# Mixture-of-experts output kept as running sums in the output tensor, instead of gathered and combined after the last block

## The chip, the cores and the metric

One core of a Trainium2 chip runs the whole kernel. The metric is the device time of one execution in microseconds (us), lower is better. Engine names: PE is TensorE (PEld its weight loads), DVE is VectorE, ACT is ScalarE, POOL is GpSimd, SP is SyncE; SPq, ACTq and POOLq are the queues from which an engine issues transfers.

## The reference, cut to what matters

```
x = x + gnn(layernorm(x))                 # 1250 nodes x 512, two graph convolutions
xn = layernorm(x)
logits = xn @ wg                          # 16 experts
top_vals, top_idx = top_k(logits, 2);  top_w = softmax(top_vals)
for e in range(16):
    h = silu(xn @ w0[e]) * (xn @ w1[e])   # 512 -> 1024
    out = out + dense_w[..., e:e+1] * (h @ wo[e])   # 1024 -> 512, weight 0 where e is not chosen
x = x + out
```

The change touches only the last part: each of the 1250 rows gets two expert rows, weighted and added to x.

## The kernel before

The kernel runs in stages: the graph part (a dense count matrix is built, two layers follow), then layer norm and router logits per tile of 128 nodes, then the routing, then the experts. Nodes lie in NT = 10 tiles of P = 128 (the last is shorter); `xt` holds x after the graph part, `xn2` its layer norm. SP stores each normed tile to `xn_rows` in DRAM.

**Routing.** DVE takes the two largest logits, ranks the tokens within each expert and gives each (token, choice) a slot: an expert's tokens fill one block of SLOTS = 224 slots (128 plus SB = 96). One-hot matrices on PE turn this about into `idx_all`: for every slot of every block its token. Then DVE works out `block_expert` (counted in `blocks_ready`), the widths of the blocks (`tokens_known`) and, after the first weights, the row numbers and weights for the end (`weight`, `sloti`, counted in `rows_known`). Blocks are ordered by their number of tokens, smallest first; with this input there are 16, and PE does blocks of at most 128 tokens with only the first part of the down projection (`n_parts` 1).

**One expert block.** Six pieces of weights of 1 MB (W0A, W1A, W0B, W1B for the two up matrices, WOA and WOB for the down matrix) come through SP. Each is rounded by ACT (`round_weights`, L658) and its remainder taken by DVE (`rest_weights`, L1021), since products are made of split numbers. PE does four pairs of up products (`g_ps`, `u_ps`), turns the next block's gathered rows (`turn_rows`), and does the down products into PSUM banks 6 and 7 (`yb_ps`). ACT makes silu (L696) and rounds the hidden rows (L701), DVE multiplies (`gated`, L1145) and takes remainders (`rest_hidden`, L1151). PE starts pair p only when `h_done` says that DVE has done pair p - 2. POOL fetches the rows of block b + 1 with two indirect transfers once PE has turned those of block b (`fetch`).

**The end of a block and of the kernel.** ACT copies bank 6 and DVE copies bank 7 to `ysb` (L706, L1177); ACT then waits for both copies and issues two stores to `y_rows` in DRAM (`store_rows`). After the second-last block POOL gathers for each tile the row of the earlier of its two slots (`low`, ten transfers, added in the last block by `add_low`), after the last one that of the later slot (`ygath`, ten transfers, L538). DVE adds each (L1186), SP stores each tile to `out`, and waits for these stores.

**Queues.** Every engine runs its instructions in the order written. SP waits, in order, for `blocks_ready` and `rows_known` before the first load of WOA and WOB:

```
            sp.wait_ge(rows_known, 1)
            ...
                for piece in (WOA, WOB):
                    sp.wait_ge(rested[piece], b + 1)
```

Near the start SP also fills `y_rows` from a zero row (5376 KB), for which DVE waits before the first layer's weights.

Of the kernel before, what the change touches and what calls it, by code (L numbers as in the profile page):

```python
# [22 lines left out]
I32 = mybir.dt.int32  # L23
# [13 lines left out]
def gnn_moe_kernel(nc, x, src, dst, W1, b1, W2, b2, wg, w0, w1, wo, out):  # L37
# [38 lines left out]
    xn_rows = nc.dram_tensor("xn_rows", [N, D], F32).ap()  # L76
    y_rows = nc.dram_tensor("y_rows", [BMAX * SLOTS, D], F32).ap()

    with ExitStack() as ctx:
        def sb(name, shape, dt=F32):  # L80
            return ctx.enter_context(nc.sbuf_tensor(name, shape, dt))
# [37 lines left out]
        zero_row = at("zero_row", 81408, [P, D])  # L119
# [58 lines left out]
        grow = at("grow", 95744, [P, 2, D])  # L178
        ysb = at("ysb", 99840, [P, 2, D])
        low = at("low", 146432, [P, NT, D])  # L180
        ygath = at("ygath", 0, [P, NT, D])
# [32 lines left out]
        weight = sb("weight", [P, 2, NT])  # L214
        rt = sb("rt", [P, 10, X])
        slotf = sb("slotf", [P, 2, NT])
        sloti = sb("sloti", [P, 2, NT], I32)
# [11 lines left out]
        idx_all = sb("idx_all", [P, 2, NIDX], I32)  # L229
        credit = sb("credit", [P, 16])  # L230
        table_load = sb("table_load", [P, 1])
        held = sb("held", [P, 3])
        idx_now = sb("idx_now", [P, 2], I32)
        ps = ctx.enter_context(nc.psum_tensor("ps", [P, 8, 512], F32))
# [3 lines left out]
        zero_set = sem("zero_set")  # L238
        y_zeroed = sem("y_zeroed")
# [53 lines left out]
        place_ready, slots_ps, rows_known = sem("place_ready"), sem("slots_ps"), sem("rows_known")  # L293
# [16 lines left out]
        st_ya, st_yb = sem("st_ya"), sem("st_yb")  # L310
        low_got, low_added = sem("low_got"), sem("low_added")
        high_got = [sem(f"high_got{t}") for t in range(NT)]
        comb = sem("comb")
        st_out = sem("st_out")
# [28 lines left out]
        def _(sp):  # L343
            sp.wait_ge(edge_pad, 1)
            for q, e in ((2, dst), (0, src)):
# [3 lines left out]
                if EREST:  # L349
# [9 lines left out]

            sp.wait_ge(zero_set, 1)  # L360
            sp.dma_start(y_rows[(X - 1) * SLOTS:BMAX * SLOTS, :].rearrange("(p j) d -> p j d", p=SLOTS // 2),
                         zero_row[0:SLOTS // 2, :].unsqueeze(1).broadcast_to([SLOTS // 2, 2 * (BMAX - X + 1), D])).then_inc(y_zeroed, 16)

# [26 lines left out]
            for t in range(NT):  # L390
                sp.wait_ge(xn_done, t + 1)
                n = P if t < NT - 1 else LAST
                sp.dma_start(xn_rows[t * P:t * P + n, :], xn2[0:n, t % 2, :]).then_inc(st_xn[t % 2], 16)
# [21 lines left out]
            for t in range(NT):  # L415
                sp.wait_ge(comb, t + 1)
                n = P if t < NT - 1 else LAST
                sp.dma_start(out[t * P:t * P + n, :], xt[0:n, t, :]).then_inc(st_out, 16)
            sp.wait_ge(st_out, 16 * NT)

        @block.gpsimd
        def _(pool):
# [51 lines left out]
            g.iota(tok[:, :], pattern=[[P, NT]], base=0, channel_multiplier=1,  # L474
# [5 lines left out]
            g.tensor_tensor(tok[:, :], tok[:, :], valid[:, :], ALU.mult).then_inc(consts, 1)  # L480

# [18 lines left out]

            def fetch(b):
                pool.wait_ge(g_trans, b + 1)
                g.tensor_copy(idx_now[:, 0:1], idx_all[:, 0, bass.ds(b, 1)]).then_inc(idx_ready, 1)  # L503
                g.tensor_copy(idx_now[0:SB, 1:2], idx_all[0:SB, 1, bass.ds(b, 1)]).then_inc(idx_ready, 1)
                pool.wait_ge(idx_ready, b * 2 + 2)
                hold(0)
                g.indirect_dma_start(out=grow[:, 0, :], out_offset=None, in_=xn_rows,
                                     in_offset=bass.IndirectOffsetOnAxis(ap=idx_now[:, 0:1], axis=0)).then_inc(gath_a, 16)
                g.indirect_dma_start(out=grow[0:SB, 1, :], out_offset=None, in_=xn_rows,
                                     in_offset=bass.IndirectOffsetOnAxis(ap=idx_now[0:SB, 1:2], axis=0)).then_inc(gath_b, 16)  # L510
# [3 lines left out]
            pool.wait_ge(st_xn[1], 16 * (NT // 2))  # L514
            fetch(0)
# [5 lines left out]
            pool.wait_ge(rows_known, 1)  # L521
            for piece in (W0A, W1A, W0B):
                pool.wait_ge(rested[piece], last_block + 1)
            pool.wait_ge(st_ya, last_block * 16 + 16)
            pool.wait_ge(st_yb, last_block * 16 + 16)
            hold(1)
            for t in range(NT):
                n = P if t < NT - 1 else LAST
                g.indirect_dma_start(out=low[0:n, t, :], out_offset=None, in_=y_rows,
                                     in_offset=bass.IndirectOffsetOnAxis(ap=sloti[0:n, 0, t:t + 1], axis=0)).then_inc(low_got, 16)  # L530

            pool.wait_ge(u_ps, last_block * PAIRS + PAIRS)
            pool.wait_ge(st_ya, last_block * 16 + 32)
            pool.wait_ge(st_yb, last_block * 16 + 32)
            hold(2)
            for t in range(NT):
                n = P if t < NT - 1 else LAST
                g.indirect_dma_start(out=ygath[0:n, t, :], out_offset=None, in_=y_rows,  # L538
                                     in_offset=bass.IndirectOffsetOnAxis(ap=sloti[0:n, 1, t:t + 1], axis=0)).then_inc(high_got[t], 16)

        @block.scalar
        def _(act):
# [160 lines left out]
            def store_rows(b):  # L703
                act.wait_ge(yb_ps, b + 2)
                act.wait_ge(st_ya, b * 16 + 16)
                s.activation(ysb[:, 0, :], ps[:, 6, :], ACT.Copy).then_inc(yb_done, 1)  # L706
                act.wait_ge(yb_done, b * 2 + 4)
                act.dma_start(y_rows[bass.ds(b * SLOTS, P), :], ysb[:, 0, :]).then_inc(st_ya, 16)
                act.dma_start(y_rows[bass.ds(b * SLOTS + P, SB), :], ysb[0:SB, 1, :]).then_inc(st_yb, 16)

            def expert(b, last):
# [19 lines left out]
                store_rows(b)  # L731
# [5 lines left out]
            expert(last_block, True)  # L737

        @block.vector
        def _(v):  # L740
# [10 lines left out]
            V.memset(zero_row[:, :], 0.0).then_inc(zero_set, 1)  # L751
            V.memset(st6[:, :, :], 0.0).then_inc(h_done, 2)

            for j, (free, n) in enumerate(((any_free, 1), (any_taken, 1), (g_trans, 1), (yb_done, 2), (st_ya, 16), (st_yb, 16),
                                            (y_done, 1), (wo_used, 1), (yb_ps, 1), (rested[WOA], 1), (rested[WOB], 1), (z_ps, 1), (z_done, 2), (y_ps, 1))):
                V.memset(credit[:, j:j + 1], 0.0).then_inc(free, n)
# [158 lines left out]
            v.wait_ge(y_zeroed, 16)  # L915
# [133 lines left out]
            then(V.tensor_tensor(tops[:, 6, :], tops[:, 5, :], tops[:, 3, :], ALU.mult))  # L1049

# [35 lines left out]
            V.tensor_copy(idx_all[:, 0, :], ps[:, 7, 0:NIDX])  # L1086
            V.tensor_copy(idx_all[0:SB, 1, :], ps[0:SB, 1, 0:NIDX]).then_inc(slots_ready, 1)
            then(V.tensor_tensor(rt[:, 5, :], rt[:, 4, :], rt[:, 2, :], ALU.add))
            bt, bt2 = btab[:, :, :], btab2[:, :, :]
# [40 lines left out]
            then(V.tensor_tensor(part[:, 0, 0, :], slotf[:, 0, :], slotf[:, 1, :], ALU.is_lt))  # L1130
            then(V.tensor_scalar(part[:, 0, 1, :], part[:, 0, 0, :], -1.0, 1.0, ALU.mult, ALU.add))
            V.tensor_tensor(part[:, 1, 0, :], slotf[:, 0, :], slotf[:, 1, :], ALU.min)
            V.tensor_tensor(part[:, 1, 1, :], slotf[:, 0, :], slotf[:, 1, :], ALU.max)
            for k in range(2):
                V.tensor_tensor(part[:, 2, 0, :], tops[:, 5, :], part[:, 0, k, :], ALU.mult)
                then(V.tensor_tensor(part[:, 2, 1, :], tops[:, 6, :], part[:, 0, 1 - k, :], ALU.mult))
                then(V.tensor_tensor(weight[:, k, :], part[:, 2, 0, :], part[:, 2, 1, :], ALU.add))
            V.tensor_copy(sloti[:, :, :], part[:, 1, :, :]).then_inc(rows_known, 1)
# [15 lines left out]
            def add_low():  # L1154
                for t in range(NT):
                    n = P if t < NT - 1 else LAST
                    v.wait_ge(low_got, 16 * NT)
                    V.scalar_tensor_tensor(xt[0:n, t, :], low[0:n, t, :], weight[0:n, 0, t:t + 1], xt[0:n, t, :], ALU.mult,
                                           ALU.add).then_inc(low_added, 1)

            def expert(b, last):
# [7 lines left out]
                if last:  # L1169
                    add_low()  # L1170
                else:
# [343 lines left out]
```

## Time and profile before

| what | us |
|---|---|
| median of 3 runs | 947.84 (944.73 to 949.84) |
| the profiled execution | 947.51 |
| span of its trace | 945.7 |
| PE busy | 841.9 (89%) |
| DVE busy | 652.3 (69%) |
| ACT busy | 423.3 (45%) |
| POOL busy | 154.3 (16%) |

What lies between the span and the time of the same execution, 1.81 us, is outside the trace. A busy share is a mean over stages with different limits, so the stages are looked at one by one: in the timeline a line gives the start, the duration, the engine, the line of the kernel and the operation, and in brackets how long the engine had been idle before and what ended that. Where a line stands for several instructions (x2), its duration is from the first start to the last end.

### The profile page before, as it was taken

The numbers are of one execution on the slowest core, as the hardware profiler recorded it, in microseconds if no ns is written. First come the engines' busy times: TensorE is split into PE (matmuls) and PEld (weight loads), VectorE is DVE, ScalarE is ACT, GpSimd is POOL, SyncE is SP. The second block draws the span as 40 slices with busy tenths as digits, with TensorE's granted clock in tenths as the row PEclk, the third lists the DMA queues.
The fourth block names the chain that finished last, engine by engine and source line by source line (L and its number), as shares of the span: only waits on it lengthen the run. The fifth ranks groups of instructions, "written<-read, shape, count | busy, mean of one in ns | idle before, by whom it ended". The sixth has DMA issues, their size and how long they took to land.

```text
span 945.7 us, 17208 instructions
## 1 busy us (share of the span) xinstructions
PE 841.9 (89%) x6323; PEld 688.4 (73%) x6340; DVE 652.3 (69%) x1267; ACT 423.3 (45%) x604; POOL 154.3 (16%) x154
## 2 busy tenths in 40 slices
PE   1668998999999999996388999999999999999990
PEld 0445887777777777785277788888899888898870
DVE  7999446665566666777868887666776666766653
ACT  1552322433443444113247776555575555664510
POOL 2001101000000000331202222222220222211434
PEclk9987999999999999996589999999999999999995
DMA  7300020001111100532079998778677778677237
GB/s 238 126 1 1 2 89 1 33 12 44 44 44 44 44 0 0 201 102 94 28 281 386 326 324 279 263 255 296 233 244 246 249 253 279 222 242 246 67 95 236
DMA packets 76580, 145.95 MB, mean 154 GB/s; under 512 B 6352, under 2 KB 10780, under 8 KB 76548
## 3 DMA queue, kind: packets, MB, share of 16 engines
q1 hardware_dynamic: 68404, 125.28, 38.8%
q0 software_dynamic: 4048, 12.92, 4.4%
q10 hardware_dynamic: 4096, 7.34, 2.1%
q8 instruction: 18, 0.29, 0.1%
q14 instruction: 14, 0.11, 0.0%
HBM read 127.56 MB, written 17.97 MB: 154 GB/s over the span
## 4 chain that ended last, share of the span: by engine, by line
PE 73%; DVE 16%; issue 4%; DMA 2%; ACT 2%; POOL 1%; ACTq 0%; SPq 0%; DVEq 0%; POOLq 0%
PE ps L1456 10%; PE ps L1343 7%; PE ps L1463 7%; PE ps L1461 7%; PE ps L1332 7%; PE ps L1478 5%; PE ps L1479 5%; DVE slots L849 5%; PE ps L1482 5%; PE ps L1251 5%; PE ps L1389 4%; PE ps L1329 4%; PE ps L1346 3%; DVE oh_lo L797 3%; DVE w_l L1021 1%
## 5 line engine op out<-in xcount | busy, mean ns | idle before, releaser
L1021 DVE TENSOR_TENSOR w_l<-raw,w_r 128x2048 bf16<-128x2048 f32 x96 | 217.8, 2283 | 11.7 <-ACT w_r L658 11.6
L658 ACT ACTIVATE w_r<-raw 128x2048 fp32r<-128x2048 f32 x96 | 181.3, 1907 | 8.7 <-DMA raw<-in_L_ffn_wo 8.7
L1456 PE MATMUL ps<-xT_r,w_r 128*128 128x224 f32 x1024 | 148.3, 288 | 10.9 <-DVE h_f L1145 6.8
L1461 PE MATMUL ps<-xT_l,w_r 128*128 128x0 bf16 x1024 | 156.1, 232 | 0.0
L1463 PE MATMUL ps<-xT_r,w_l 128*128 128x0 bf16 x1024 | 154.8, 233 | 0.0
L1456 PEld LDWEIGHTS ps<-xT_r,w_r 128*128 128x128 f32 x1024 | 127.2, 194 | 10.2 <-DVE h_f L1145 7.4
L1478 PE MATMUL ps<-w_r,hT_r 128*128 128x512 f32 x232 | 101.4, 437 | 1.8 <-DVE hT_l L1151 1.7
L1461 PEld LDWEIGHTS ps<-xT_l,w_r 128*128 128x128 bf16 x1024 | 96.9, 98 | 3.1
L1463 PEld LDWEIGHTS ps<-xT_r,w_l 128*128 128x128 bf16 x1024 | 97.9, 97 | 0.1
L1145 DVE TENSOR_TENSOR h_f<-ps,sil 128x448 f32<-128x448 f32 x64 | 39.9, 623 | 83.4 <-PE ps L1463 76.8
L1479 PE MATMUL ps<-w_r,hT_l 128*128 128x512 f32 x232 | 91.2, 393 | 0.0
L503 POOL COPY idx_now<-idx_all 128x1 int32 (+1 forms) x17 | 23.9, 1408 | 342.3 <-PE ps L1432 318.5
L1343 PE MATMUL ps<-W_r,z_r 128*128 128x512 f32 x160 | 75.2, 470 | 2.9 <-DVE z_l L946 2.9
L641 ACT ACTIVATE z_f<-ps,b_now 128x256 f32<-128x256 f32 x80 | 37.7, 472 | 88.4 <-PE ps L1332 88.2
L1332 PE MATMUL ps<-agg_l,W_b 128*128 128x256 bf16 x320 | 75.0, 275 | 0.0
L1295 PE MATMUL ps<-slots,oh_lo 128*128 128x320 f16 x240 | 47.8, 360 | 30.4 <-DVE slots L849 28.5
L1332 PE MATMUL ps<-agg_b,W_l 128*128 128x256 bf16 x320 | 74.2, 273 | 0.0
L954 DVE TENSOR_TENSOR yacc<-ps,yacc 128x512 f32<-128x512 f32 x80 | 54.5, 688 | 20.7 <-PE ps L1346 20.3
L696 ACT ACTIVATE sil<-ps 128x448 f32<-128x448 f32 x64 | 34.6, 541 | 71.1 <-PE ps L1463 61.5
L1343 PE MATMUL ps<-W_r,z_l 128*128 128x512 f32 x160 | 63.6, 397 | 0.0
L471 POOL TENSOR_TENSOR pow_out<-pow_in,minus_half 128x9 f32<-128x9 f32 (+1 forms) x11 | 18.7, 1696 | 264.3 <-DVE pow_in L1001 261.2
L1482 PE MATMUL ps<-w_l,hT_r 128*128 128x512 bf16 x232 | 61.3, 382 | 0.0
(264 smaller groups left out, 1473.9 us busy)
## 6 DMA issues: line engine op xcount, KB each, us to landing
raw<-in_L_ffn_w SPq DMA_DIRECT2D x64, 1024.0 KB, 7.0
raw<-in_L_ffn_wo SPq DMA_DIRECT2D x32, 1024.0 KB, 5.2
raw<-in_L_gnn_W SPq DMA_DIRECT2D x16, 512.0 KB, 3.7
y_rows<-zero_row SPq DMA_DIRECT2D x1, 5376.0 KB, 19.3
y_rows<-ysb ACTq DMA_DIRECT2D x16, 256.0 KB, 5.4
y_rows<-ysb ACTq DMA_DIRECT2D x16, 192.0 KB, 5.3
x_in<-in_x SPq DMA_DIRECT2D x1, 2304.0 KB
x_re<-in_x SPq DMA_DIRECT2D x9, 256.0 KB, 2.7
```

Source lines behind the costliest of these rows:

```text
L658: s.activation(w_r[:, m, half, :], raw[piece][:, :], ACT.Copy).then_inc(rounded[piece], 1)
L954: V.tensor_tensor(yacc[:, t, :], ps[:, t % 4, :], yacc[:, t, :], ALU.add).then_inc(y_done, 1)
L1021: V.tensor_tensor(w_l[:, m, half, :], raw[piece][:, :], w_r[:, m, half, :].bitcast(F32), ALU.subtract).then_inc(rested[piece], 1)
L1295: T.matmul(into, oh_lo[:, bass.ds(firsts[w % FETCH] + i, 1), :].rearrange("p o n -> p (o n)"), slots[:, w % SETS, i, :], start=i == 0, sto ...
L1332: last = T.matmul(ps[:, 4 + (c * HQ + h) % 4, 0:ZC], w[:, k, cols], a[:, k, nodes], start=False, stop=k == KT - 1 and w is W1_l)
L1343: T.matmul(ps[:, t % 4, :], z[:, c % 2, h, a * P:(a + 1) * P], W2_r[:, h, :], start=h == 0 and z is z_r, stop=False)
L1456: T.matmul(into(j), w_r[:, mat, half, lo:lo + P], xT_r[:, k, :], start=j == 0 and k == 0, stop=False)
L1461: T.matmul(into(j).shape_from_register(wide), w_top[:, mat, half, 2 * lo + 1:2 * (lo + P):2], xT_l[:, k, :].shape_from_register(wide), sta ...
L1463: last = T.matmul(into(j).shape_from_register(wide), w_l[:, mat, half, lo:lo + P], xT_top[:, k, 1:2 * SLOTS:2].shape_from_register(every_o ...
L1478: T.matmul(ps[0:n, bank, :], hT_r[:, m, lo:lo + n], w_r[:, 2, half, cols], start=m == 0, stop=False)
L1479: T.matmul(ps[0:n, bank, :], hT_l[:, m, lo:lo + n], w_r[:, 2, half, cols], start=False, stop=False)
L1482: last = T.matmul(ps[0:n, bank, :], hT_top[:, m, 2 * lo + 1:2 * (lo + n):2], w_l[:, 2, half, cols], start=False, stop=m == MT - 1)
```

## The change

The kernel no longer has `y_rows`, `ysb`, `low`, `ygath`, `weight` and `sloti`. `out` itself holds x plus what the blocks so far have added.

- SP stores every tile of `xt` to `out` beside its normed tile. `xn_rows` gets 16 more columns, in which SP stores each token's 16 gate weights (two transfers, `st_gates`); POOL waits for them before the first fetch.
- Each block's rows are now: POOL gathers the current sums of the block's tokens from `out` (`fetch_sums`), DVE computes sum + share * product straight from PSUM for both parts (two instructions), POOL scatters them to `out` (`put_sums`, unused slots are out of bounds and skipped). ACT stores nothing.
- POOL's order for block b: the share column of block b + 1, the rows of block b + 2, the two scatters of block b, then, when these have landed, the two gathers of sums for block b + 1.
- SP waits for `tokens_known` and `st_gates` where it waited for `rows_known`; the zero fill and DVE's wait for it are gone. DVE makes the gate weights and a second table of indices in the routing. The kernel ends with the last block's scatters, for which ACT waits.

```diff
+                sp.dma_start(out[t * P:t * P + n, :], xt[0:n, t, :]).then_inc(st_x2, 16)
...
+            sp.wait_ge(gates_ready, 1)
+            gates = gate[:, 1, :].rearrange("p (t e) -> p t e", e=X)
+            sp.dma_start(xn_rows[0:(NT - 1) * P, D:D + X].rearrange("(t p) e -> p t e", p=P), gates[:, 0:NT - 1, :]).then_inc(st_gates, 16)
+            sp.dma_start(xn_rows[(NT - 1) * P:N, D:D + X], gates[0:LAST, NT - 1, :]).then_inc(st_gates, 16)
             sp.wait_ge(blocks_ready, 1)
...
-            sp.wait_ge(rows_known, 1)
+            sp.wait_ge(tokens_known, 1)
+            sp.wait_ge(st_gates, 32)
...
-            for t in range(NT):
-                sp.wait_ge(comb, t + 1)
-                n = P if t < NT - 1 else LAST
-                sp.dma_start(out[t * P:t * P + n, :], xt[0:n, t, :]).then_inc(st_out, 16)
-            sp.wait_ge(st_out, 16 * NT)
...
+            def take_share(b):
+                own = pool.value_load(block_expert[0:1, bass.ds(b, 1)], min_val=0, max_val=X - 1)
+                pool.wait_ge(g_trans, b + 2)
+                g.tensor_copy(share_next[:, 0:1], grow[:, 0, bass.ds(own + D, 1)]).then_inc(share_taken, 1)
+                g.tensor_copy(share_next[0:SB, 1:2], grow[0:SB, 1, bass.ds(own + D, 1)]).then_inc(share_taken, 1)
+                pool.wait_ge(share_taken, b * 2 + 2)
+            def use_share(b):
+                g.tensor_copy(share[:, :], share_next[:, :]).then_inc(share_ready, 1)
+            def fetch_sums(b):
+                g.tensor_copy(idx_sum[:, :], idx_all[:, bass.ds(b, 1), :].rearrange("p o c -> p (o c)")).then_inc(sum_idx, 1)
+                pool.wait_ge(sum_idx, b + 1)
+                hold(1)
+                g.indirect_dma_start(out=part_sum[:, 0, :], **rows_at(out, idx_sum, 0)).then_inc(sum_got, 16)
+                g.indirect_dma_start(out=part_sum[0:SB, 1, :], **rows_at(out, idx_sum, 1)).then_inc(sum_got, 16)
+            def put_sums(b):
+                for a, n in ((0, P), (1, SB)):
+                    pool.wait_ge(yb_done, b * 2 + 3 + a)
+                    hold(2 + a)
+                    g.indirect_dma_start(out=out, out_offset=bass.IndirectOffsetOnAxis(ap=idx_sum[0:n, 2 + a:3 + a], axis=0),
+                                         in_=new_sum[0:n, a, :], in_offset=None, bounds_check=N - 1, oob_is_err=False).then_inc(sum_put, 16)
...
             fetch(0)
+            pool.wait_ge(st_x2, 16 * NT)
+            pool.wait_ge(slots_ready, 2)
+            fetch_sums(0)
...
-            with pool.Fori(0, last_block + 1) as b:
-                fetch(b + 1)
+            take_share(0)
+            use_share(0)
+            fetch(1)
+            with pool.Fori(0, last_block) as b:
+                take_share(b + 1)
+                fetch(b + 2)
+                put_sums(b)
+                use_share(b + 1)
+                pool.wait_ge(sum_put, b * 32 + 32)
+                fetch_sums(b + 1)
+            put_sums(last_block)
...
-                store_rows(b)
...
+            V.tensor_tensor(g3(2), g3(4), over(tops[:, 5, :]), ALU.mult)
+            then(V.tensor_tensor(g3(3), g3(5), over(tops[:, 6, :]), ALU.mult))
+            V.tensor_tensor(g3(1), g3(2), g3(3), ALU.add).then_inc(gates_ready, 1)
...
-                v.wait_ge(st_yb, b * 16 + 16)
-                V.tensor_copy(ysb[0:SB, 1, :], ps[0:SB, 7, :]).then_inc(yb_done, 1)
+                v.wait_ge(share_ready, b + 1)
+                v.wait_ge(sum_got, b * 32 + 32)
+                for a, n in ((0, P), (1, SB)):
+                    V.scalar_tensor_tensor(new_sum[0:n, a, :], ps[0:n, 6 + a, :], share[0:n, a:a + 1], part_sum[0:n, a, :],
+                                           ALU.mult, ALU.add).then_inc(yb_done, 1)
```

## Rows read from the trace of the kernel before

**Rows 1.** Stretches: length, busy PE, PEld, DVE, ACT, POOL, granted clock, DMA share, GB/s.

```profile
472.45:501.32 28.87, 24.51 (x225) 21.45 (x226) 19.79 (x28) 15.38 (x16) 6.62 (x6) 0.87 0.82 299
501.32:524.00 22.68, 19.17 (x225) 16.10 (x226) 19.31 (x18) 16.20 (x18) 4.73 (x5) 1.00 1.05 385
524.00:546.75 22.75, 21.44 (x225) 18.45 (x226) 19.48 (x18) 16.31 (x18) 4.12 (x5) 1.00 0.96 327
...
600.00:920.30 320.30, 320.24 (x2735) 274.82 (x2743) 212.63 (x191) 176.27 (x181) 71.63 (x61) 1.00 0.67 227
920.30:945.70 25.40, 0.00 (x0) 0.00 (x0) 8.02 (x11) 0.60 (x1) 10.69 (x11) 0.57 0.67 220
```

**Rows 2.** Timeline from the last matmuls on.

```profile
919.20 1.04 PE L1482 MATMUL ps<-w_l,hT_r 128*128 128x512 bf16 x4
...
920.37 0.69 DVE L1177 COPY ysb<-ps 96x512 f32<-96x512 f32 x1 [2.16 <-PE ps L1482]
...
924.10 0.19 POOL L499 TENSOR_TENSOR held<-ones 128x1 f32<-128x1 f32 x1 [15.14 <-DMA y_rows<-ysb]
924.76 1.00 POOL L538 DMA_INDIRECT ygath<-y_rows,sloti  x1 [0.48 <-issue]
...
928.19 0.75 DVE L1186 SCALAR_TENSOR_TENSOR xt<-ygath,weight,xt 128x512 f32<-128x512 f32 x1 [7.13 <-DMA ygath<-y_rows,sloti]
```

**Rows 3.** Timeline from the routing into block 0, several engines.

```profile
449.88 0.17 DVE L1054 COPY rt<-ps 128x16 f32<-128x16 f32 x1 [0.84 <-PE ps L1417]
...
462.84 1.55 POOL L507 DMA_INDIRECT grow<-xn_rows,idx_now  x1 [0.19 <-issue]
...
466.73 1.09 PE L1429 MATMUL ps<-ident,grow 128*128 128x128 f32 x4 [5.85 <-DMA grow<-xn_rows,idx_now]
...
469.21 0.17 DVE L1117 CAST block_width<-width_f 1x32 int32<-1x32 f32 x1
...
477.02 0.18 DVE L1138 CAST sloti<-part 128x20 int32<-128x20 f32 x1
478.07 0.62 DVE L1145 TENSOR_TENSOR h_f<-ps,sil 128x448 f32<-128x448 f32 x1 [0.88 <-PE ps L1463]
...
478.19 0.97 SPq L386 DMA_DIRECT2D raw<-in_L_ffn_wo  x2
...
483.81 1.91 ACT L658 ACTIVATE w_r<-raw 128x2048 fp32r<-128x2048 f32 x1 [7.25 <-DMA raw<-in_L_ffn_wo]
...
489.17 1.19 PE L1456 MATMUL ps<-xT_r,w_r 128*128 128x224 f32 x8 [4.09 <-DVE h_f L1145]
```

**Rows 4.** Timeline of the end of block 0 and block 1; ACT queue and DVE.

```profile
505.67 0.40 ACTq L708 DMA_DIRECT2D y_rows<-ysb  x1
...
507.74 0.62 DVE L1145 TENSOR_TENSOR h_f<-ps,sil 128x448 f32<-128x448 f32 x1 [2.26 <-ACT sil L696]
509.47 2.29 DVE L1021 TENSOR_TENSOR w_l<-raw,w_r 128x2048 bf16<-128x2048 f32 x1 [1.10 <-ACT w_r L658]
```

**Rows 5.** Timeline of POOL's fetches in two later blocks, with DVE beside.

```profile
568.36 4.48 DVE L1021 TENSOR_TENSOR w_l<-raw,w_r 128x2048 bf16<-128x2048 f32 x2
...
568.56 5.07 POOL L509 DMA_INDIRECT grow<-xn_rows,idx_now  x1 [0.30 <-issue]
...
675.12 1.86 POOL L503 COPY idx_now<-idx_all 128x1 int32 x1 [21.99 <-PE ps L1432]
...
679.24 2.28 POOL L509 DMA_INDIRECT grow<-xn_rows,idx_now  x1 [0.30 <-issue]
...
685.93 0.69 DVE L1177 COPY ysb<-ps 96x512 f32<-96x512 f32 x1 [2.99 <-PE ps L1482]
```

**Rows 6.** Transfers by line: issues, KB each, median us from issue to landing.

```profile
y_rows<-zero_row SPq DMA_DIRECT2D x1, 5376.0 KB, 19.3
...
grow<-xn_rows,idx_now POOLq DMA_INDIRECT x34, 5.5
...
b1c<-in_L_gnn_b SPq DMA_DIRECT2D x1, 8.0 KB, 10.1
```

More of the change, by code:

```diff
@@ L74, in gnn_moe_kernel @@
     assert MAXG * U >= ET and HW < SPREAD and P % W == 0 and U * P + 1 < 4096 and WHOLE < NW and NW % FETCH == 0
[L76 to L77 removed]
+    xn_rows = nc.dram_tensor("xn_rows", [N, D + X], F32).ap()
     with ExitStack() as ctx:
@@ L177, in gnn_moe_kernel @@
         sil = at("sil", 92160, [P, 2, 2, SLOTS])
[L178 to L181, printed above, removed]
+        grow = at("grow", 95744, [P, 2, D + X])
+        part_sum = at("part_sum", 51200, [P, 2, D])
+        new_sum = at("new_sum", 55296, [P, 2, D])
         z_b = at("z_b", 192512, [P, 2, HQ, ZC], BF16)
@@ L309, in gnn_moe_kernel @@
         yb_done = sem("yb_done")
[L310 to L314, printed above, removed]
+        sum_idx, share_taken, share_ready = sem("sum_idx"), sem("share_taken"), sem("share_ready")
+        sum_got, sum_put = sem("sum_got"), sem("sum_put")
         HM = M // 2
@@ new lines, in fetch @@
+                g.indirect_dma_start(out=grow[0:SB, 1, :], **rows_at(xn_rows, idx_now, 1)).then_inc(gath_b, 16)
+            def take_share(b):
[4 more added lines that the diff above has]
+                pool.wait_ge(share_taken, b * 2 + 2)
@@ L514, in _ @@
             pool.wait_ge(st_xn[1], 16 * (NT // 2))
+            pool.wait_ge(st_gates, 32)
             fetch(0)
+            pool.wait_ge(st_x2, 16 * NT)
+            pool.wait_ge(slots_ready, 2)
+            fetch_sums(0)
             pool.wait_ge(blocks_ready, 1)
             last_block = pool.value_load(block_expert[0:1, 32:33], min_val=X - 1, max_val=BMAX - 1)
-            with pool.Fori(0, last_block + 1) as b:
-                fetch(b + 1)
[L521 to L539, printed above, removed]
+            take_share(0)
[9 more added lines that the diff above has]
+            put_sums(last_block)
         @block.scalar
@@ L737, in _ @@
             expert(last_block, True)
+            act.wait_ge(sum_put, last_block * 32 + 32)
+            s.activation(table_load[:, 0:1], dinv[:, 0:1], ACT.Copy)
         @block.vector
@@ L1128, in _ @@
                 rest_weights(piece, 1)
[L1130 to L1138, printed above, removed]
             v.wait_ge(blocks_ready, 1)
@@ L1152, in rest_hidden @@
                                 ALU.subtract).then_inc(h_split, 1)
[L1154 to L1159, printed above, removed]
             def expert(b, last):
@@ L1168, in expert @@
                     rest_hidden(b, p)
-                if last:
-                    add_low()
-                else:
+                if not last:
                     take_xT(b + 1)
@@ L1181, in _ @@
             expert(last_block, True)
-            for t in range(NT):
-                n = P if t < NT - 1 else LAST
-                v.wait_ge(low_added, t + 1)
-                v.wait_ge(high_got[t], 16)
-                V.scalar_tensor_tensor(xt[0:n, t, :], ygath[0:n, t, :], weight[0:n, 1, t:t + 1], xt[0:n, t, :], ALU.mult,
-                                       ALU.add).then_inc(comb, 1)
         @block.tensor
```

59 lines of the change are left out of this document (27 added, 32 removed).

## The prediction, made before the changed kernel was run

> **What bounds the kernel now.** I read the page first: PE is busy for 89% of the span, which says that only stretches in which PE waits are to be had. So I cut the expert stage at the first matmul of each block and asked for busy times [rows 1]. From 600 us to the last matmul PE is busy for 320.24 of 320.30 us: there the change can only lose. Elsewhere PE waits: 25.40 us at the end without one matmul, and in blocks 0, 1 and 2. In block 1 (22.68 us) PE works 19.17 us and DVE 19.31, so neither sets the pace alone; in block 2 PE already works 21.44 of 22.75.
>
> The timeline says what the waits are. At the end [rows 2], the last four matmuls end at 919.20 + 1.04 = 920.24; the last rows go to PSUM copies, to `y_rows`, and only when they have landed does POOL start at 924.10 to gather; the ten gathers, their additions and the stores fill the rest. In block 0 [rows 3], SP issues the first WOA and WOB at 478.19, because it waits for `sloti`, written at 477.02, while the block widths were known at 469.21. ACT then idles 7.25 us for WOA, DVE stands behind ACT, and PE waits 4.09 us for a product that DVE has queued behind the remainder of WOA. In blocks 1 and 2 [rows 4] ACT waits at a block's end for DVE's copy before its two stores (first issue 505.67), so its silu of the next block is late: DVE idles 2.26 us for it, and then 1.10 us for the rounded WOA.
>
> **The end.** Removed: the store, the wait for it, ten gathers, ten additions, ten stores. In their place: two DVE operations, two scatters, one wait. From PE's last matmul: 0.13 us until DVE starts (920.37), 0.75 us for the first (the row of L1186 has the same operation and size), about 0.05 to wake POOL, then hold and gap as at 924.10 to 924.76, 0.66: the first scatter is issued at 1.6 us. It takes 1.00; gap, hold and gap again cost 1.0, so the second starts at 3.6. No scatter stands in the trace. The nearest rows are gathers of the same row size: on quiet queues 3.43 us from issue to the first use (924.76 to 928.19) [rows 2], and 5.5 us median among weight loads [rows 6]; zero is excluded since the data must land. I take 4.0, nearer the first, as the weight loads are over. With 0.3 for ACT's wait and last instruction: 7.9 us (7.3 to 9.5). Before it was 945.7 - 920.24 = 25.46. Gain **17.5**.
>
> **Block 0.** SP now waits for the widths: its loads come 477.02 - 469.21 = 7.8 us earlier, less the DVE work that the routing gets. Added there: three operations on 128x160 for the gates, which stand in front of a wait of 0.84 us for PE at 449.88, and some five small ones for the tables. The small row at 469.21 took 0.17 us [rows 3]; 0.1 to 0.2 each, partly overlapped, gives 0.5 to 1.0. The three gate operations lie between 3 x 0.17 and 3 x 0.62 (the 128x448 rows), about 1.0, of which 0.84 is covered. I take 0.7 together for the delay of the widths, and with it of PE's first product. POOL makes one copy less before its first fetch, which is issued at 462.84 and for which PE waits until 466.73 [rows 3]; that pays for the later tables. WOA then lands about 7.1 us earlier, at 476.7, when ACT is just about to be free, so 7.25 us of idle vanish. DVE's first product goes from 478.07 to 478.8. From there I follow block 1: 523.99 - 507.74 = 16.25 us from that product to the next block's first matmul [rows 1, 4], less the 1.10 for WOA, 15.15. Block 1 starts at 493.9 instead of 501.32.
>
> **Blocks 1 and 2.** ACT's store goes, so 2.26 and 1.10 go; DVE gets two operations of 0.75 for one copy of 0.69 [rows 2], 0.8 more, of which I take 0.7 as successive ones overlap a little. Block 1: 22.68 - 3.36 + 0.7 = 20.0 (above PE's 19.17, so it can be). Block 2: PE's own 21.44 binds, 21.5. Block 3 starts at 493.9 + 20.0 + 21.5 = 535.4 instead of 546.75: 11.3 us, all kept if no later block stalls.
>
> **POOL's new loop.** This is the added wait. DVE at a block's end waits for `sum_got`; behind it stand all of the next block's products, and PE after two pairs. The chain from a block's last matmul, which no row of before shows as a whole: first DVE operation 0.75; hold, gap, scatter, gap, hold, gap (0.5 + 1.0 + 0.8); 5.5 for landing, the median under load; index copy 1.86 (675.12), hold and gap 0.5; first gather 1.0 and 0.3; second gather 5.5 to landing [rows 2, 5, 6]. Sum 17.7 us. In the later blocks a period is (920.24 - 546.75) / 13 = 28.7, so 11 us are left. POOL must also be back in time: from 675.12 a fetch took 6.4 us to 681.52, the share copies add some 0.8, and the block's product came at 685.93: 3.6 us left. So nothing is lost from block 3 on. In blocks 1 and 2, with 20.0 and 21.5, only 2 to 4 us are left, and there DVE hardly rests: the fetch at 568.56 took 5.07 us, beginning inside two remainders of 4.48 us and ending 0.79 after them, where a free one takes 1.0 [rows 2, 5]. Four issues and five small operations per loop: between nothing and 4 x 4 = 16 us more. A later fetch, also beside a remainder, took 2.28 (679.24), so I stay near the lower end and take 1.5 us lost in sum; the range gets up to 6.
>
> The Trainium skill, page "SBUF — State Buffer", section "SBUF: two separate sides", calls the pair of ports that VectorE and GpSimd share an exclusive lock held for a whole instruction, also when a VectorE instruction has two SBUF inputs, against a GpSimd one that reads SBUF. This speaks against a change that puts ten more POOL instructions into each block (fifteen for five); the row at 568.56 agrees. If each of the nine in the chain stood behind a remainder, the rival of late sums below would be what happens, up to 6 us above my forecast.
>
> **The rest.** The zero fill goes; it lands 19.3 us after its issue near the start [rows 6], and DVE waits for it only before the first layer, behind the whole building of counts: between nothing and 19.3, and I take nothing, because the counts cover it. The ten stores of `xt` are SP issues of about 0.5 us (0.97 for two at 478.19), beside PE's work: nothing; if uncovered, W1B comes 0.5 later. The gate weights are some 1250 pieces of 64 bytes. The nearest row is the load of b1c, 8 KB in 4-byte pieces, 10.1 us [rows 6]; between nothing and 10.1 from about 450 us (449.88), so they land before 460.5 while POOL's fetch is issued at 462.84 [rows 3]: nothing. Two such times one after the other would be 470.3, 7.5 late.
>
> The Trainium skill, page "DMA: Bandwidth & Descriptors", section "Specifications", says that pieces under 512 B make the transfer engine read, modify and write. No row here shows a store of that kind; by it the sum would tend to the rival of late gate weights.
>
> **Sum.** 947.51 (945.7 span, 1.81 around it) - 11.3 + 1.5 - 17.5 = 920.2. The profiled execution stands 0.33 under the median, so 920 against it as well.
>
> **Rivals.** *The sums are late in blocks 1 and 2*: POOL's loop sets their pace, so blocks 1 and 2 win nothing or lose up to 3 us against before. For it: 5.07 at 568.56; against it: DVE's stalls open the port to POOL. Only block 0's 7.4 and the end's 17.5 are left: 922.6, or 926 with the loss. *The gate weights land late*: block 0 starts up to 7.5 us later: 928. Against it: the load that took 10.1 us has more pieces (2048), and smaller ones. *The loop is longer than a long block* (the other side): if a scatter takes so long that the loop passes the period, each of 13 blocks is stretched. With 28.7 a period and 27.3 us gained, it is slower than before from 28.7 + 27.3 / 13 = 30.8 us, against my 17.7: landings of 12 us instead of 5.5. At 34 us it would be 920 + 13 x 5.3 = 989. *More is won*: the clock granted in block 0 was 0.87 of full [rows 1]; if the wait at 489.17 cost that, its 28.87 us hold up to 3.8 more, and with no late sums (1.5) and the quicker landing (0.6) it is 914.
>
> **How the numbers follow.** Forecast (915 to 922) 0.54; late sums (922 to 927) 0.24; late gate weights (to 929) 0.07; more won (under 915) 0.08; loop too long 0.04; a cost that no row shows and that cancels the gain 0.03 (0.02 to no change, 0.01 to slower). The range 913 to 929 leaves out the last two and parts of the outer ones, under 2 in 10. One measurement of this kernel tells about 0.5% (4.7 us) from no change. Faster 0.93, same 0.02, slower 0.05.
>
> **What would show it.** Right: no matmul in the last 7 to 10 us; the first WOA issue near 471 and no wait of ACT for it over 2 us; PE starting block 3 near 535; from there PE busy without gaps; DVE's two operations at a block's end waiting for PE, not for a transfer. Wrong: DVE waiting for `part_sum` from block 3 on (the loop), PE waiting for the first rows past 468 (the gates), a scatter landing over 6 us at the end.

## The result, and the profile after

The changed kernel takes 932.84 us (median, 931.67 to 935.97); beside it the kernel before took 947.66. The ratio is 0.9851, interval 0.9814 to 0.9887: 1.5% faster, where 920.0 was forecast and 913 to 929 given as the range. The profiled execution took 932.24 us, with a span of 930.5. The sum was 920.2, so 12.0 us of it are to be found.

Cut at the first matmuls of blocks 0, 1, 2 and 3 and at the end of the last matmul, the changed kernel's windows read (length, busy PE, PEld, DVE, ACT, POOL, granted clock, DMA share, GB/s):

```profile
472.06:494.00 21.94, 21.87 (x223) 19.74 (x226) 18.49 (x17) 16.17 (x16) 7.37 (x7) 0.92 1.03 376
494.00:513.24 19.24, 18.80 (x225) 16.03 (x226) 19.24 (x19) 15.36 (x16) 14.48 (x6) 1.00 1.05 383
513.24:541.79 28.55, 22.51 (x223) 20.19 (x226) 20.74 (x19) 16.42 (x17) 21.04 (x19) 0.88 0.91 314
541.79:918.07 376.28, 373.37 (x3213) 320.73 (x3236) 255.03 (x230) 200.15 (x202) 217.47 (x196) 1.00 0.71 241
918.07:930.50 12.43, 0.00 (x0) 0.00 (x0) 1.40 (x2) 0.20 (x1) 2.37 (x4) 0.69 0.11 36
```

Beside [rows 1]: block 0 fell from 28.87 to 21.94 us, block 1 from 22.68 to 19.24, the end from 25.40 to 12.43. Those are gains. Block 2 grew from 22.75 to 28.55, and from block 3 to the last matmul it is 376.28 where it was 920.24 - 546.75 = 373.49. POOL's busy time went from 154.3 to 307.5 us. It issues 64 scatters and gathers of sums in place of 20 gathers at the end, and 44 transfers more would be some 44 us at the 1.0 us of a free one.

DVE's operation at a block's end (first the start, then the duration; here the rows of its first blocks and some later ones) says what happened in block 2:

```profile
496.91 1.40 DVE L1172 SCALAR_TENSOR_TENSOR new_sum<-ps,share,part_sum 128x512 f32<-128x512 f32 x2
524.66 1.41 DVE L1172 SCALAR_TENSOR_TENSOR new_sum<-ps,share,part_sum 128x512 f32<-128x512 f32 x2 [7.81 <-DMA part_sum<-out,idx_sum]
548.59 1.40 DVE L1172 SCALAR_TENSOR_TENSOR new_sum<-ps,share,part_sum 128x512 f32<-128x512 f32 x2 [3.86 <-DMA part_sum<-out,idx_sum]
575.83 1.41 DVE L1172 SCALAR_TENSOR_TENSOR new_sum<-ps,share,part_sum 128x512 f32<-128x512 f32 x2 [7.30 <-DMA part_sum<-out,idx_sum]
...
741.61 1.40 DVE L1172 SCALAR_TENSOR_TENSOR new_sum<-ps,share,part_sum 128x512 f32<-128x512 f32 x2 [3.75 <-DMA part_sum<-out,idx_sum]
769.81 1.40 DVE L1172 SCALAR_TENSOR_TENSOR new_sum<-ps,share,part_sum 128x512 f32<-128x512 f32 x2 [3.00 <-PE ps L1472]
```

The sums of block 1 were 7.81 us late for DVE. Behind that wait stand block 2's hidden products, so PE, which had started block 2 at 513.24, stops after two pairs and waits 5.97 us:

```profile
526.65 2.05 PE L1446 MATMUL ps<-xT_r,w_r 128*128 128x224 f32 x8 [5.97 <-DVE h_f L1147]
```

When PE goes on after this wait, its granted clock is at first 0.50, the lower of its two levels (1.2 GHz of 2.4); the window's row:

```profile
526.65:530.00 3.35, 3.35 (x23) 3.28 (x24) 3.35 (x4) 2.89 (x4) 3.32 (x2) 0.50 0.12 35
```

PE is busy for 22.51 us in block 2, where it was 21.44 before [rows 1], 1.07 us more for the same products: besides the wait the late sums cost clock.

The sums then stay late in all of blocks 1 to 9 (63.5 us of DVE's waiting in all), nearly all of it hidden from PE: from block 3 on PE stands still for 376.28 - 373.37 = 2.9 us, before for nothing. Why they are late stands in POOL's timeline from the end of block 0 on, with DVE's beside it (`held` is a one-column product, POOL's "hold", which stands ahead of its transfers):

```profile
497.73 0.19 POOL L493 TENSOR_TENSOR held<-ones 128x1 f32<-128x1 f32 x1 [2.15 <-DVE new_sum L1172]
498.53 3.41 POOL L528 DMA_INDIRECT out<-new_sum,idx_sum  x1 [0.61 <-issue]
501.98 2.91 POOL L493 TENSOR_TENSOR held<-ones 128x1 f32<-128x1 f32 x1
505.05 3.89 POOL L528 DMA_INDIRECT out<-new_sum,idx_sum  x1 [0.16 <-issue]
508.93 2.50 POOL L515 COPY share<-share_next 128x2 f32<-128x2 f32 x1
513.48 3.41 POOL L518 COPY idx_sum<-idx_all 128x4 int32 x1 [2.06 <-DMA out<-new_sum,idx_sum]
516.98 0.19 POOL L493 TENSOR_TENSOR held<-ones 128x1 f32<-128x1 f32 x1
517.31 1.03 POOL L521 DMA_INDIRECT part_sum<-out,idx_sum  x1
518.64 0.92 POOL L522 DMA_INDIRECT part_sum<-out,idx_sum  x1 [0.30 <-issue]
```

```profile
498.76 2.27 DVE L1024 TENSOR_TENSOR w_l<-raw,w_r 128x2048 bf16<-128x2048 f32 x1
...
502.03 2.27 DVE L1024 TENSOR_TENSOR w_l<-raw,w_r 128x2048 bf16<-128x2048 f32 x1
504.23 0.61 DVE L1153 TENSOR_TENSOR hT_l<-h_f,hT_r 128x448 fp32r<-128x448 f32 x1
...
512.37 4.48 DVE L1024 TENSOR_TENSOR w_l<-raw,w_r 128x2048 bf16<-128x2048 f32 x2
```

A one-column operation of POOL takes 0.19 us at 497.73 and 2.91 at 501.98. The second ends at 504.89, 0.05 us after DVE's remainder at 502.03 and the remainder of the hidden rows behind it (504.23 + 0.61). The index copy at 513.48 begins inside the first of DVE's pair of remainders and ends at 516.89, 0.04 after the second: POOL got no turn between the two. From the start of DVE's sums at 496.91 to the next ones at 524.66 (the chain) it is 27.75 us.

The end is not the landing. The timeline from the last DVE operation on, and the drain, a DRAIN instruction at the end of POOL's program (one row: durations in ns, then the start in us):

```profile
918.21 1.40 DVE L1172 SCALAR_TENSOR_TENSOR new_sum<-ps,share,part_sum 128x512 f32<-128x512 f32 x2 [9.85 <-PE ps L1472]
919.04 0.20 POOL L493 TENSOR_TENSOR held<-ones 128x1 f32<-128x1 f32 x1 [21.53 <-DVE new_sum L1172]
919.82 1.02 POOL L528 DMA_INDIRECT out<-new_sum,idx_sum  x1 [0.58 <-issue]
920.88 0.20 POOL L493 TENSOR_TENSOR held<-ones 128x1 f32<-128x1 f32 x1
921.24 0.95 POOL L528 DMA_INDIRECT out<-new_sum,idx_sum  x1 [0.16 <-issue]
924.01 0.20 ACT L742 ACTIVATE table_load<-dinv 128x1 f32<-128x1 f32 x1 [16.39 <-DMA out<-new_sum,idx_sum]
```

```profile
L78 POOLq DRAIN  x1: 9968/9968/9968, 920.3 to 920.3; - x1
```

The last rows have landed at 924.01, 5.9 us after the last matmul, but POOL's drain lasts to 930.3. Its row begins while POOL is still at its scatters; from the end of the second (922.19) it is 8.1 us. In the kernel before the same row ends at 944.2, just inside SP's wait for its stores (span 945.7), so it cost nothing there:

```profile
L79 POOLq DRAIN  x1: 15354/15354/15354, 928.8 to 928.8; - x1
```

### The profile page after: what moved, and what is told of

The parts are those of the page before. It is cut to its first block, busy times and chain, and to the rows that moved or that the text cites. A ratio compares the mean times of both kernels' runs of the same rounds, so it can differ in the third digit from the quotient of the medians.

```text
span 930.5 us, 17335 instructions
## 1 busy us (share of the span) xinstructions
PE 837.2 (90%) x6283; PEld 687.9 (74%) x6340; DVE 647.0 (70%) x1256; ACT 414.1 (45%) x589; POOL 307.5 (33%) x294
## 4 chain that ended last, share of the span: by engine, by line
PE 61%; DVE 14%; issue 10%; POOL 7%; DMA 6%; ACT 1%; POOLq 1%; SPq 0%; DVEq 0%; ACTq 0%
PE ps L1446 8%; PE ps L1333 7%; PE ps L1322 7%; DVE slots L853 5%; PE ps L1453 5%; PE ps L1451 5%; PE ps L1241 5%; DMA out<-new_sum,idx_sum 5%; PE ps L1379 5%; PE ps L1319 4%; PE ps L1336 3%; PE ps L1468 3%; PE ps L1469 3%; PE ps L1472 3%; DVE oh_lo L801 3%
## 5 line engine op out<-in xcount | busy, mean ns | idle before, releaser
L1172 DVE SCALAR_TENSOR_TENSOR new_sum<-ps,share,part_sum 128x512 f32<-128x512 f32 (+1 forms) x32 | 22.5, 744 | 88.3 <-DMA part_sum<-out,idx_sum 63.5
L528 POOL DMA_INDIRECT out<-new_sum,idx_sum x32 | 73.8, 2305 | 11.8 <-issue 11.8
L493 POOL TENSOR_TENSOR held<-ones 128x1 f32<-128x1 f32 x65 | 42.8, 659 | 74.6 <-DVE new_sum L1172 71.6
```

The lines of the kernel that those rows point to most:

```text
L528: g.indirect_dma_start(out=out, out_offset=bass.IndirectOffsetOnAxis(ap=idx_sum[0:n, 2 + a:3 + a], axis=0), in_=new_sum[0:n, a, :], in_off ...
```

## The experiments

Each ratio is to the kernel before, run beside it (medians 947.36 to 947.48). The theory after this reading: DVE's remainders hold POOL (late sums: some 8 us), POOL's drain is the end (some 4 us), and block 0's gain is SP's wait. The rivals: the sums are late because scatters land slowly, or because the loop has too many transfers; the end is the landing plus something that the trace puts down to POOL.

**e1_early_wo: only SP's wait, in the kernel before.**

```
-            sp.wait_ge(rows_known, 1)
+            sp.wait_ge(tokens_known, 1)
```

> The kernel before with one line changed: SP waits for the block widths instead of the row numbers before it loads WOA and WOB. Theory (the late SP wait is what block 0 lost): ACT's idle time for WOA goes, block 1 starts near 494 instead of 501.3, the rest keeps its length, about 940.5 us. Rival (block 0's gain in the changed kernel comes from the lighter end of the routing or from ACT): block 1 starts near 500, above 945 us.

Measured: 941.07 us, ratio 0.9935 (0.9918 to 0.9951). From block 0's first matmul (470.89) to block 2's (515.44) it is 44.55 us, against 524.00 - 472.45 = 51.55 [rows 1]: 7.0 us won, and kept to the end. Block 1 starts at 493.32, so block 0 takes 22.43 us where it took 28.87. SP's wait alone is thus 6.4 of the 6.9 us that block 0 gained in the changed kernel; no run separates the other 0.5. Block 1 still takes 22.12 us here, where ACT's stores stand as before: its gain in the changed kernel is not that of the earlier start.

**e2_dve_lets_pool_issue: DVE waits behind its sums until POOL has issued the scatters.**

```
                                            ALU.mult, ALU.add).then_inc(yb_done, 1)
+                if not last:
+                    v.wait_ge(share_ready, b + 2)
```

> The changed kernel, but after its two operations at a block's end DVE waits until POOL has issued both scatters. Theory (the shared port stretches POOL's scatters, holds and copies in the chain from one block's sums to the next): the two scatters and the hold between them take about 2.5 us instead of 10, DVE stands still for about 3.5 us a block, and its wait for the sums in block 1 falls from 7.8 us to under 1; block 3 starts 2 to 6 us earlier than 541.8, about 928 us. Rival (the scatters are slow by themselves or by the weight traffic): they take as long, DVE stands still for over 10 us in every block, over 940 us.

Measured: 928.59 us, ratio 0.9803 (0.9786 to 0.9819). A wait more on the busy engine made the kernel 4 us faster. POOL's timeline of the same place:

```profile
497.02 1.03 POOL L528 DMA_INDIRECT out<-new_sum,idx_sum  x1 [0.60 <-issue]
498.07 0.21 POOL L493 TENSOR_TENSOR held<-ones 128x1 f32<-128x1 f32 x1
498.45 0.95 POOL L528 DMA_INDIRECT out<-new_sum,idx_sum  x1 [0.16 <-issue]
499.38 0.21 POOL L515 COPY share<-share_next 128x2 f32<-128x2 f32 x1
503.92 2.31 POOL L518 COPY idx_sum<-idx_all 128x4 int32 x1 [4.32 <-DMA out<-new_sum,idx_sum]
```

The first four instructions take 2.4 us in place of 12.7, and no wait for the sums is left in DVE's list; instead it waits for POOL, at most 3.28 us at a time and 32.4 us in ten blocks. The transfers are the same in number and size, and the landing is as long as before: from the end of the second scatter's issue to POOL's going on it is 4.52 us here (499.40 to 503.92) and 4.54 in the changed kernel (508.94 to 513.48). So neither slow landing nor the number of transfers made the sums late.

**e7_wait_after_gate: the same with less waiting.** DVE's wait for `share_ready` goes from in front of the sums to the next block's first product, ahead of the first remainder.

```
                     gated(b, p)
+                    if p == 0:
+                        v.wait_ge(share_ready, b + 1)
...
-                v.wait_ge(share_ready, b + 1)
```

> The changed kernel, in which VectorE's wait for the block's weights of the sum (POOL's scaling and the sums' gathers stand ahead of it) is taken before the first remainder of the gate instead of in front of the add, so that the four remainders and the four-times wider operations of the next block don't start until POOL has issued its scatters; nothing is left out. Theory (VectorE's remainders hold POOL's scatters and small operations): POOL's scatters take about 1.0 us each instead of 3.4 to 3.9, its hold and scaling 0.2 instead of 2.9 and 2.5, the sums are there before the add, VectorE waits for POOL some 2.7 us in the short blocks and nothing in the long ones, and the time is about 927, like the run in which VectorE waited right behind the add. Rival (the sums are late because the scatters' landing is slow, and the wait of the earlier run helped by chance): the add still waits over 3 us for the sums and the time is above 931.

Measured: 925.63 us (924.14 to 927.44), ratio 0.9778 (0.9759 to 0.9797), the lowest median of the versions that compute the whole result (e6's below, 927.33, can't be told from it). DVE waits for POOL 6.8 us in three blocks and never for the sums. From the first matmul of block 0 to that of block 3 it is 66.19 us (69.73 in the changed kernel), block 3 takes 27.10 (28.13), from block 4 to the last matmul it is 346.41 (348.15). So the late sums cost 3.5, 1.0 and 1.7 us there, beyond what e7's own waits cost.

**e8_one_source_immediate and e9_one_source_column: DVE's remainders read one tile.** The subtraction is left out: the "remainder" is the raw weights times a constant, or times a column of ones.

```
-                V.tensor_tensor(w_l[:, m, half, :], raw[piece][:, :], w_r[:, m, half, :].bitcast(F32),
-                                ALU.subtract).then_inc(rested[piece], 1)
+                V.tensor_scalar(w_l[:, m, half, :], raw[piece][:, :], 0.000244, None, ALU.mult).then_inc(rested[piece], 1)
```

> The changed kernel, in which VectorE's remainder of the expert weights (128 x 2048, float32 to bfloat16) is made from one tile instead of two: the raw weights times a constant; the subtraction of the rounded weights is left out, so the numbers of the output are those of other remainders. Theory A (POOL is held by operations of VectorE that read two tiles, and an operation that reads one leaves it alone): the scatter issues take about 1.0 us beside them, POOL's hold and copies 0.2, the sums are there before the add, and the time is near 926. Theory B (a one-source operation on the same data holds POOL as well, for as long as it runs): if it runs the 2.28 us of the subtraction, POOL's rows stay at 3.4 to 3.9 and 2.5 to 2.9 us and the time at 933; if it runs in about half of that, POOL's rows shrink by about that half (scatters some 2.2, small operations 1.3) and the sums come in time or nearly.

> As the run beside it, but the multiplier is a column of a tile of ones (one value for each partition) instead of a constant; the subtraction is left out too. It shows whether the form of the scalar changes the duration of VectorE's operation and the holding of POOL. Theory A: POOL's rows are short (scatters 1.0 us) in both runs. Theory B: POOL's rows go with VectorE's duration, about 1 us longer for a scatter or a small operation than VectorE's operation beside it, in both runs.

Measured: 919.9 us, ratio 0.9702 (0.9685 to 0.9718) for e8; 919.23 in one execution for e9. In e8 DVE's operation takes 1.23 us instead of 2.28, and POOL and DVE read:

```profile
499.95 1.53 POOL L528 DMA_INDIRECT out<-new_sum,idx_sum  x1 [0.16 <-issue]
501.48 0.46 POOL L515 COPY share<-share_next 128x2 f32<-128x2 f32 x1
...
506.23 1.19 POOL L493 TENSOR_TENSOR held<-ones 128x1 f32<-128x1 f32 x1
```

```profile
500.14 1.23 DVE L1024 TENSOR_SCALAR w_l<-raw 128x2048 bf16<-128x2048 f32 x1 [0.25 <-ACT w_r L670]
501.29 0.62 DVE L1152 TENSOR_TENSOR hT_l<-h_f,hT_r 128x448 fp32r<-128x448 f32 x1
...
506.14 1.23 DVE L1024 TENSOR_SCALAR w_l<-raw 128x2048 bf16<-128x2048 f32 x1 [0.25 <-ACT w_r L670]
```

POOL's operation at 506.23 ends at 507.42, DVE's one-source operation at 507.37; the scatter at 499.95 ends 0.11 after one. So Theory A falls: one source holds POOL too, but only while it runs, and at half the length the sums come nearly in time (0.26 us of waiting in block 1, none later). In e9 the scatter took 1.54 and the hold 1.21. DVE's own work is shorter as well here, so the time is no price of the holding alone.

**e4_scatter_adds and e6_adds_and_wait: no gathers of sums.** The scatters add to `out` themselves, and DVE multiplies by the weight alone. e6 also has e7's wait.

```
-                hold(1)
-                g.indirect_dma_start(out=part_sum[:, 0, :], **rows_at(out, idx_sum, 0)).then_inc(sum_got, 16)
-                g.indirect_dma_start(out=part_sum[0:SB, 1, :], **rows_at(out, idx_sum, 1)).then_inc(sum_got, 16)
...
-                                         in_=new_sum[0:n, a, :], in_offset=None, bounds_check=N - 1, oob_is_err=False).then_inc(sum_put, 16)
+                                         in_=new_sum[0:n, a, :], in_offset=None, bounds_check=N - 1, oob_is_err=False, compute_op=ALU.add).then_inc(sum_put, 16)
...
-                    V.scalar_tensor_tensor(new_sum[0:n, a, :], ps[0:n, 6 + a, :], share[0:n, a:a + 1], part_sum[0:n, a, :],
-                                           ALU.mult, ALU.add).then_inc(yb_done, 1)
+                    V.tensor_scalar(new_sum[0:n, a, :], ps[0:n, 6 + a, :], share[0:n, a:a + 1], None, ALU.mult).then_inc(yb_done, 1)
```

> The changed kernel, but the sums are neither gathered nor added by DVE: DVE only multiplies by the share, and the scatter adds to the output. Theory (the chain from scatter to gather to DVE sets the pace of blocks 1 and 2 and costs a little in later ones): block 2 takes 21.5 us instead of 28.6, block 3 starts near 535, the later blocks lose nothing, about 922.5 us. Rival (POOL is the bound, or an adding scatter lands several times later than a plain one): DVE waits for the scatter instead, 930 us or more.

> Both: no gathers of sums, the scatters add to the output themselves, and VectorE waits for POOL's weights of the sum before the first remainder of the gate; nothing is left out. Theory: without the sums' gathers and their landing (5.5 us) POOL's loop fits into a short block, and with its scatters beside no remainder they cost about 1.0 to 1.5 us each; the next block's rows are there in time, PE waits for none of them, the short blocks take about 21.5 us and the time is 923 to 926. Rival (the adding scatter is itself slow to issue or to land, and that sets the loop): scatters stay above 3 us without VectorE's remainders beside them, and the time stays at about 928.8.

Measured: e4 928.77 us, ratio 0.9808 (0.9791 to 0.9824); e6 927.33, ratio 0.9783 (0.9764 to 0.9801). Both missed: two transfers fewer per block, and not faster than e7. In e4 DVE waits for POOL only 0.2 us in all, but POOL's scatters are held as before, its next fetch then falls beside DVE's remainders too and is late, PE waits 3.1 and 2.3 us for `grow`, and block 2 takes 29.8 us (511.19 to 540.97):

```profile
496.55 4.00 POOL L525 DMA_INDIRECT out<-new_sum,idx_sum  x1 [0.62 <-issue]
500.01 2.88 POOL L493 TENSOR_TENSOR held<-ones 128x1 f32<-128x1 f32 x1
503.05 4.42 POOL L525 DMA_INDIRECT out<-new_sum,idx_sum  x1 [0.16 <-issue]
...
519.91 3.99 POOL L504 DMA_INDIRECT grow<-xn_rows,idx_now  x1 [0.15 <-issue]
```

In e6 the scatters, no longer beside remainders, take 1.64 and 1.48 us (1.03 and 0.95 in e2), so DVE waits longer for them, 16.0 us in 14 blocks against e7's 6.8 in three. At the quiet end it is 4.85 us from the second scatter's start to the landing (918.27 to 923.12) against 2.77 in the changed kernel (921.24 to 924.01): an adding scatter lands 2.1 us later, 0.5 of which is its longer issue (1.45 for 0.95).

**e3_last_rows_by_sp: the last block's rows stored by SP.** They go to a scratch tensor in two stores and not to `out`, so the output lacks the last block's share.

```
+            sp.dma_start(y_last[0:P, :], new_sum[:, 0, :]).then_inc(st_last, 16)
+            sp.dma_start(y_last[P:SLOTS, :], new_sum[0:SB, 1, :]).then_inc(st_last, 16)
...
-            put_sums(last_block)
```

> The changed kernel, but the last block's two parts of the sums are stored by SP as they stand to a scratch tensor, so the last block's sums are left out of the output. Theory (the kernel's end is POOL's drain, about 8 us after its last software transfer): the drain is over long before, and the span ends within 5 us of the last matmul instead of 12.4, about 925.5 us. Rival (a fixed stretch of 6 us follows the last instruction whatever it is): 12 us remain, over 931 us.

Measured: 926.75 us (924.16 to 929.45), ratio 0.9779 (0.9752 to 0.9806). From the last matmul (921.36) to the end of the span it is 4.74 us in place of 12.43, though these stores too must land. POOL's drain is there, off the path: 7.9 us from POOL's last instruction (899.86 + 0.92) to 908.7:

```profile
L79 POOLq DRAIN  x1: 10672/10672/10672, 898.0 to 898.0; - x1
```

The last matmul itself was 3.3 us later than in the changed kernel's profile (921.36 against 918.07): the same loop with late sums, whose DVE waits reached 9.3 to 9.5 us in blocks 3 and 4.

**e5_pool_waits_landing: is the drain counted from the issue, the landing, or from POOL's last instruction?**

```
             put_sums(last_block)
+            pool.wait_ge(sum_put, last_block * 32 + 32)
+            hold(4)
```

> The changed kernel, in which POOL, after it has issued the last block's two scatters, waits until both have landed and writes one more column of its scratch tile; nothing is left out. In the changed kernel the last scatter's issue ended at 922.2 us, its rows had landed at 924.0, and POOL's drain ended at 930.3. Theory A (the drain runs a time of its own from the last software transfer's issue, whatever POOL does in between): POOL's wait ends near 924.1, inside the drain's time, and the end stays at about 930.5, the time at 932.5. Rival B (the drain takes some 8 us from when POOL reaches it): the end moves by the wait, to about 932.5, the time to about 934.5 or more. Rival C (the drain only waits for the landing, and what it shows behind that is something else's): with the landing waited for already the drain is short, the end at about 925 and the time at about 927.

Measured: 933.67 us, ratio 0.985 (0.983 to 0.9869), which the median alone can't tell from the changed kernel. The profile can:

```profile
925.75 0.19 POOL L493 TENSOR_TENSOR held<-ones 128x1 f32<-128x1 f32 x1 [1.87 <-DMA out<-new_sum,idx_sum]
```

```profile
L78 POOLq DRAIN  x1: 8313/8313/8313, 925.7 to 925.7; - x1
```

With every row landed, the drain still lasts from 925.7 to 934.0, 8.1 us from the end of POOL's last instruction (925.94), and from the last matmul (919.77) to the end of the span (934.3) it is 14.5 us in place of 12.43. Rival B holds: the drain has a length of its own from where POOL is through, and waits for no landing. A and C fall.

## Why the prediction was wrong, by its steps

- **Block 0** was right in its cause: ACT's wait for the first WOA was 0.29 us, and e1 shows that SP's wait made it. Block 1 was to start at 493.9 and started at 494.00, 7.3 us earlier than before; that this is so close is luck. DVE's first product came at 477.52 (forecast 478.8), and from it to block 1 it was 16.48 us (forecast 15.15): the two errors cancel.
- **Block 1** was right, with a gain forecast a little low: it took 19.24 us, forecast 20.0.
- **"POOL's new loop"** failed, in its size. The chain was 27.75 us instead of 17.7, and with periods of 20 us the sums were late from block 1 on. The step "I stay near the lower end and take 1.5 us lost in sum; the range gets up to 6" is where: the price had been read from one bad row (5.07) and one good one (2.28), and the place of POOL's instructions beside DVE's program did not enter it. The two scatters, the hold, the share copy and the index copy came right behind DVE's sums, where four remainders and two more follow each other; they took 3.41 + 3.89 + 2.91 + 2.50 + 3.41 = 16.1 us, and free ones 1.02 + 0.95 + 0.20 + 0.21 + 0.19 = 2.6. Not all of it lengthens the chain: the two scatters and the hold between them add 8.0 us and the index copy 1.55 (forecast as 1.86), while the share copy lies under the scatter's landing, which took what was forecast. In the sum: block 2 took 28.55 instead of 21.5 (7.05 more: PE's wait of 5.97 and the 1.07 of the lower clock, which the prediction put at nothing), block 1 0.76 less, and "nothing is lost from block 3 on" cost 2.79. With 0.1 from block 0 that is 9.2 us where 1.5 stood: 7.7 of the miss. The last matmul's end came out at 918.07 where the sum had 910.4.
- **Why the lateness lasted nine blocks** though a period has 28 us: late sums push DVE's whole block behind, so its next products are waiting, remainders follow the sums at once, the next scatters again meet them, and the chain takes 27 us again (548.59 to 575.83). It ends when DVE has caught up with PE: behind the sums at 741.61 DVE waits for PE's product, and the scatters are free (the rows below). In e5, otherwise the same loop, the waits ended after the third; that they last is not certain in every execution.

```profile
743.22 1.02 POOL L528 DMA_INDIRECT out<-new_sum,idx_sum  x1 [0.58 <-issue]
...
745.02 0.62 DVE L1147 TENSOR_TENSOR h_f<-ps,sil 128x448 f32<-128x448 f32 x1 [2.00 <-PE ps L1453]
```

- **"The end"** failed in what sets it. The landing came sooner than forecast: 5.9 us after the last matmul instead of 7.6, since the second scatter started at 3.2 (forecast 3.6) and landed 2.77 us later (forecast 4.0). Wrong was "with 0.3 for ACT's wait and last instruction: 7.9": POOL's drain set the end at 12.43, 4.5 us more. In the trace of before the drain's row stands, 6.1 us from POOL's last gather (938.01) to 944.2, but SP's stores ended later, and the sum put the drain at nothing. With the 7.7 that is 12.2, less 0.1 outside the trace and roundings: the 12.0.
- **Costed at nothing, and nothing:** the zero fill and the stores of `xt` (block 0 starts at 472.06, before at 472.45; in the other runs' profiles between 470.2 and 473.4, with e1, which still has the fill, at 470.89, so a cost of a microsecond would not show) and the gate weights: PE's turning of the first rows started at 465.33 and had waited for `block_expert`; for the rows it waited 0.47 us, before its second part.
- **The rivals:** late sums (0.24) happened, and in blocks 0 to 2 at the rival's own price: they won 5.0 us against before (541.79 for 546.75), which is its 7.4 less 2.4 of the up to 3 that it allowed. That the later blocks lose (2.8) and that the drain ends the kernel (4.5) it did not have, so the time lies above its 926 and above the range. One sign of being wrong that the prediction named came true: DVE waiting for `part_sum` from block 3 on. The loop never grew longer than a long block: 376.28 us for 13 blocks are 28.9 each.

The Trainium skill, page "SBUF — State Buffer", section "SBUF: two separate sides", was cited against the change, and the runs agree with it: the pair of ports is held for whole instructions, and a software transfer's descriptors wait too (3.41 and 3.89 us where free ones took 1.0). The page also says that a one-source float32 copy from SBUF to SBUF takes the lock, as it runs in a mode with both ports. e8's operation is a product and no copy, but it too took about half the time (1.23 us for 2.28) and held POOL for its length.

What stays open: e7 is still 5.6 us above the forecast of 920.0. POOL's drain is 4.5 of it, and no run joins e7's wait with last stores by SP; how much the short blocks could still give is not shown. Open is also why the drain took 6.0 to 6.6 us from POOL's last row in the kernel before, e1, e4 and e6, and 7.9 to 8.1 in the others.

## What to carry to other kernels

Before you put more small instructions on POOL, look at which DVE operations stand beside them at that very place, not at a mean: behind DVE's result come DVE's next long operations, and a wait of 3 us on DVE that lets POOL issue first can pay for itself. When the last work of a kernel goes to another engine, read the drain rows of that engine in the kernel before: what was hidden behind a later queue becomes the end. A store that must be POOL's own is best not the last thing it does.

## What the runs showed of the hardware

- POOL's drain at the end of the program lasted 7.9 to 8.1 us from its last instruction in the changed kernel, e2, e3, e5, e7, e8 and e9, with every transfer already landed in e5 as well; 6.0 to 6.1 in the kernel before, e4 and e6, and 6.6 in e1.
- POOL's small operations (one to four columns) end 0.03 to 0.05 us after the end of DVE's SBUF-only operation beside them, whether that reads two tiles (2.28 us) or one (1.23 us), and where two such follow each other (512.37, 4.48 us for both) after the second. Beside DVE's sums, which read PSUM and one tile, the hold at 497.73 took 0.19 us: they don't hold POOL.
- A scatter that adds took 1.45 to 1.64 us to issue (e6) where a plain one took 0.95 to 1.03 (e2), and at the quiet end it landed 2.1 us later, counted from the start of the issue.
- After 5.97 us without a matmul PE's granted clock was 0.50 over the next 3.35 us, and 0.96 over the 5 us after those (526.65 to 535.00).
